# A graph network's last normalisation stage: three lags in place of two, rings of three and four slots, early residual loads

**Trace summary.** The page is one execution under the profiler, slowest core; times in us unless marked ns, Lnnn a source line. Parts: engine busy times, 40 slices in busy tenths (PEclk is TensorE's granted clock), DMA queues, the critical chain, the costliest instruction groups (busy, mean ns, idle before and its releaser), DMA issues.

```text
span 5211.6 us, 34801 instructions
## 1 busy us (share of the span) xinstructions
PE 1623.8 (31%) x8230; PEld 1362.0 (26%) x8230; DVE 2747.6 (53%) x5257; ACT 995.9 (19%) x1421; POOL 3068.9 (59%) x2679
## 2 busy tenths in 40 slices
PE   0116341333444522522504255688000055200000
PEld 0016341222333411421503234577000033200000
DVE  7771266571114677003656700377788255777355
ACT  0003110111222210211201022355114022233000
POOL 2777677777741257776787777322047777067422
PEclk9999996776676555555958677776555566555555
DMA  3131211003555421122110045554145611000233
GB/s 131 25 128 40 73 31 27 19 15 126 179 186 203 185 83 29 32 57 59 30 27 16 15 153 196 213 205 174 42 144 171 214 23 24 0 13 16 75 120 115
DMA packets 176244, 471.12 MB, mean 90 GB/s; under 512 B 57175, under 2 KB 73696, under 8 KB 176113
## 3 DMA queue, kind: packets, MB, share of 16 engines
q1 hardware_dynamic: 92912, 388.55, 21.0%
q0 software_dynamic: 83200, 81.09, 7.9%
HBM read 257.09 MB, written 220.92 MB: 92 GB/s over the span
## 4 chain that ended last, share of the span: by engine, by line
POOL 39%; DVE 21%; issue 14%; PE 10%; DMA 9%; ACT 4%; SPq 2%; DVEq 1%; ACTq 0%; POOLq 0%
POOL arena L654 24%; POOL corr_dram L683 9%; PE ps L1017 7%; DVE arena L1312 6%; POOL agg_dram L699 5%; DVE pool_b L1312 3%; DVE pool_a L1312 3%; DVE scratch L1321 2%; PE ps L1140 2%; DMA agg_dram<-arena 2%; DVE small L1321 2%; POOL small L709 1%; DMA pool_b<-in_x 1%; DMA pool_a<-in_x 1%; DMA pool_a<-gat_table 1%
## 5 line engine op out<-in xcount | busy, mean ns | idle before, releaser
L683 POOL DMA_INDIRECT corr_dram<-arena,out_i x800 | 874.2, 1093 | 262.7 <-issue 262.7
L1312 DVE TENSOR_TENSOR arena<-arena 128x40 f32<-128x40 f32 (+5 forms) x551 | 328.4, 615 | 1263.9 <-ACT arena L727 1167.9
L709 POOL TENSOR_TENSOR small<-small,power 128x20 f32<-128x20 f32 x60 | 211.5, 3526 | 819.6 <-DVEq L1306 819.6
L727 ACT ACTIVATE tr<-ps 128x256 f32<-128x256 f32 (+1 forms) x760 | 383.0, 510 | 1525.0 <-PE ps L1054 854.9
L654 POOL DMA_INDIRECT arena<-pair_dram,pair_i x400 | 458.7, 1147 | 162.4 <-issue 127.4
L654 POOL DMA_INDIRECT arena<-point_dram,src_i x200 | 236.4, 1182 | 263.9 <-DMA point_dram<-pool_b 203.3
L699 POOL DMA_INDIRECT agg_dram<-arena,out_i x200 | 242.8, 1214 | 222.9 <-DVEq L1306 159.6
L1312 DVE TENSOR_TENSOR pool_b<-pool_b 128x128 f32<-128x128 f32 (+1 forms) x1275 | 317.1, 290 | 22.2
L654 POOL DMA_INDIRECT arena<-in_x,dst_i x200 | 203.8, 1019 | 151.0 <-DVEq L1306 90.4
L1017 PE MATMUL ps<-base_w,tr 128*128 128x256 f32 x800 | 233.2, 438 | 103.3 <-ACT tr L727 103.3
L654 POOL DMA_INDIRECT arena<-point_dram,dst_i x200 | 224.3, 1121 | 60.9 <-issue 60.9
(11 more groups left out here) (291 smaller groups left out, 4858.7 us busy)
## 6 DMA issues: line engine op xcount, KB each, us to landing
arena<-corr_dram SPq DMA_DIRECT2D x80, 640.0 KB, 6.6
corr_dram<-pool_a SPq DMA_DIRECT2D x40, 640.0 KB, 8.3
u_dram<-arena SPq DMA_DIRECT2D x40, 640.0 KB, 3.0
r_dram<-arena SPq DMA_DIRECT2D x40, 640.0 KB, 4.8
pair_dram<-arena SPq DMA_DIRECT2D x20, 820.0 KB, 3.5
corr_dram<-arena,out_i POOLq DMA_INDIRECT x800, 2.1
xc_dram<-arena SPq DMA_DIRECT2D x20, 640.0 KB, 6.5
pool_a<-u_dram SPq DMA_DIRECT2D x20, 640.0 KB, 5.2
```

The source lines that it names most:

```text
L683: gp.indirect_dma_start(corr_dram[d], bass.IndirectOffsetOnAxis(ap=out_i[d][0:P, t:t + 1], axis=0), G[d][:, t, 0:D], None, bounds_check=li ...
L709: GP.tensor_tensor(small[0:P, 4 + s, :], small[0:P, 2 + s, :], power[0:P, 1:2].broadcast_to([P, CN]), ALU.pow).then_inc(ph["rstd"], 1)
L727: return A.activation(dst, src, ACT.Copy)
L1312: link(V.tensor_tensor(o, x, y, op), w)
```

**Old kernel.**

| what | us |
|---|---|
| median of 3 executions (lowest, highest) | 5217.06 (5216.11, 5222.61) |
| profiled execution, its span | 5213.33, 5211.6 |
| last scatter's issue ends; first load of the last stage is issued | 4888.49; 4889.66 |
| last stage, VectorE busy, ScalarE busy, GpSimd's powers | 185.8, 25.4, 70.5 |
| VectorE waits in it for GpSimd, for ScalarE | 81.1, 32.0 |
| one 128x1280 operation of VectorE, one 128x20, one power of GpSimd | 1.49, 0.18, 3.53 |
| last multiply starts, ends | 5204.18, 5205.67 |

**Reference program.**

```python
def _layernorm(x, axis=-1, eps=1e-05):
    m = jnp.mean(x, axis=axis, keepdims=True)
    v = jnp.var(x, axis=axis, keepdims=True)
    return (x - m) / jnp.sqrt(v + eps)
...
    x = _layernorm(x + _L0_gnn_ref(x, edge_index, edge_weight, ...), axis=-1)
    x = _layernorm(x + _L1_gnn_ref(x, edge_weight1, edge_index, node_vec1, ...), axis=-1)
    return x
```

**Change tried.** The last stage of SyncE, ScalarE and VectorE is written out chunk by chunk, with no loop. VectorE's pass c now does the sum of chunk c, the final multiply of chunk c-2 and the variance of chunk c-1. The residual has a ring of four slots, three of them in `scratch`; `agg_dram`'s chunks and the outputs have rings of three, and the squares keep two. The first three residual chunks are issued before the wait for the scatter. From then on each step of SyncE issues the loads of chunk c, then waits for the output of chunk c-2 and stores it. GpSimd's code is as before.

```diff
-        FIN = sems("fin", ("w", "sq", "var", "rstd", "rows"), ("load", "store"))
+        FIN = sems("fin", ("w", "sq", "var", "rstd", "rows"))
+        s_fin_load = [sem(f"s_fin_load{k}") for k in range(3)]
+        s_fin_store = [sem(f"s_fin_store{k}") for k in range(3)]
...
-        f_x, f_5, f_q, f_o = ([area((2 * k + s) * CN * D, CN, D) for s in range(2)] for k in range(4))
+        f_x = [unit(scratch[0:P, k * CN * D:(k + 1) * CN * D]) for k in range(3)] + [area(0, CN, D)]
+        f_5 = [area((1 + k) * CN * D, CN, D) for k in range(3)]
+        f_o = [area((4 + k) * CN * D, CN, D) for k in range(3)]
+        f_q = [area((7 + k) * CN * D, CN, D) for k in range(2)]
...
         def sp_final(sp):
             ph = FIN
+
+            def load_x(c):
+                if c >= 4:
+                    sp.wait_ge(ph["rows"], c - 3)
+                sp.dma_start(flat(f_x[c % 4]), chunk(x0_dram, c, D, CN)).then_inc(s_fin_load[c % 3], 16)
+
+            def load_5(c):
+                if c >= 3:
+                    sp.wait_ge(ph["w"], c - 2)
+                sp.dma_start(flat(f_5[c % 3]), chunk(agg_dram, c, D, CN)).then_inc(s_fin_load[c % 3], 16)
+
+            for c in range(3):
+                load_x(c)
             sp.wait_ge(HE["scattered"], 16 * TE)
-            for s in range(2):
-                load(s, s)
-            with sp.Fori(0, NCHUNK // 2 - 1) as it:
-                for s in range(2):
-                    hold(sp, "sp", ph["rows"], it * 2 + s + 1)
-                    load(s, it * 2 + s + 2)
-                    store(s, it * 2 + s)
...
+            for c in range(NCHUNK + 2):
+                if c < NCHUNK:
+                    load_5(c)
+                    if c >= 3:
+                        load_x(c)
+                if c >= 2:
+                    sp.wait_ge(ph["rows"], c - 1)
+                    for rows, tile in outer_parts(out, flat(f_o[(c - 2) % 3]), c - 2, D, CN):
+                        sp.dma_start(rows, tile).then_inc(s_fin_store[(c - 2) % 3], 16)
+            for c in range(NCHUNK - 3, NCHUNK):
+                sp.wait_ge(s_fin_store[c % 3], 32 * (c // 3 + 1))
...
         def act_final(act):
-            steps(act, NCHUNK, lambda it, s, c: act_square(act, FIN, "w", "sq", c + 1, f_q[s], f_x[s]))
+            for c in range(NCHUNK):
+                act.wait_ge(FIN["w"], c + 1)
+                if c >= 2:
+                    act.wait_ge(FIN["var"], c - 1)
+                A.activation(f_q[c % 2], f_x[c % 4], ACT.Square).then_inc(FIN["sq"], 1)
...
-            pipelined(dve, NCHUNK, 1, final)
+            def summed(c):
+                x, mean = f_x[c % 4], small[0:P, 0, :]
+                dve.wait_ge(s_fin_load[c % 3], 32 * (c // 3 + 1))
+                tt(x, x, cols(scale[:, c * CN:(c + 1) * CN]), ALU.mult)
+                tt(x, x, f_5[c % 3], ALU.add)
+                center(x, mean, CN)
+                done(ph["w"])
+
+            def variance(c):
+                v = small[0:P, 2 + c % 2, :]
+                dve.wait_ge(ph["sq"], c + 1)
+                red(v, f_q[c % 2])
+                ts(v, v, 1.0 / D, 1e-5, ALU.mult, ALU.add)
+                done(ph["var"])
+
+            def normed(c):
+                dve.wait_ge(ph["rstd"], c + 1)
+                if c >= 3:
+                    dve.wait_ge(s_fin_store[c % 3], 32 * (c // 3))
+                tt(f_o[c % 3], f_x[c % 4], cols(small[0:P, 4 + c % 2, :]), ALU.mult)
+                done(ph["rows"])
+
+            for c in range(NCHUNK + 2):
+                if c < NCHUNK:
+                    summed(c)
+                if c >= 2:
+                    normed(c - 2)
+                if 0 <= c - 1 < NCHUNK:
+                    variance(c - 1)
+                reset()
```

More of the change, by code:

```diff
@@ L585, in sp_final @@
             ph = FIN
-            sp.wait_ge(HE["scattered"], 16 * TE)
[L588 to L595, removed]
-            for s in range(2):
-                load(s, s)
-            with sp.Fori(0, NCHUNK // 2 - 1) as it:
-                for s in range(2):
-                    hold(sp, "sp", ph["rows"], it * 2 + s + 1)
-                    load(s, it * 2 + s + 2)
-                    store(s, it * 2 + s)
[L603 to L606, removed]
+            def load_x(c):
[8 more added lines that the diff above has]
+                load_x(c)
+            sp.wait_ge(HE["scattered"], 16 * TE)
+            for c in range(NCHUNK + 2):
[9 more added lines that the diff above has]
+                sp.wait_ge(s_fin_store[c % 3], 32 * (c // 3 + 1))
         @block.sync
@@ L2200, in _ @@
             ph = FIN
[L2202 to L2219, removed]
-            pipelined(dve, NCHUNK, 1, final)
-            reset()
+            def summed(c):
[25 more added lines that the diff above has]
+                reset()
             reset()
```

**Forecast.** Transfers were to bound the last stage: 26.3 us to normed(0), 17 periods of 15.4 us (262), 14.6 for two chunks and 5.9 tail make 308.8 us against 321.9, 13 us less: 5204 us, range 5188 to 5217.

**Effect.** Run time stayed within half a per cent, up by 0.26%.

| what | before | after |
|---|---|---|
| median of 20 executions, us (lowest, highest) | 5215.59 (5208.67, 5228.38) | 5228.51 (5222.42, 5243.76) |
| profiled execution, its span | 5213.33, 5211.6 | 5222.42, 5220.7 |
| last stage: first load after the scatter to the end | 321.9 | 336.8 |
| VectorE waits in the stage: for transfers after the first load, for GpSimd, for ScalarE | 0, 81.1, 32.0 | 121.3, 7.6, 0 |
| mean share of the 16 DMA engines, 4960 to 5060 us | 0.40 | 0.35 |

The kernel became slower: ratio 1.0026, 95% interval 1.0020 to 1.0032, that is 13 us. The stage itself is 14.9 us longer in the trace. (The profiled execution was the fastest of its 20, and its stage began at 4883.86 us; code ahead of the stage, which no version changes, let it begin anywhere from 4883.9 to 4902.3 us in the profiles of this case. So stages are compared by their own length.)

What follows compares the result with a forecast made beforehand.

Steps and rivals of the forecast that it cites:

- The main cause: Last stage: loads of chunk c stand behind the store of chunk c-3 in SyncE's queue, so transfers enter the loop.
- the two old waits: VectorE's waits in each last-stage chunk, some 1.6 us for ScalarE's squares and 4.13 us for GpSimd's power; both go.
- The prediction's aside: Last stage, if transfers kept up: a chunk would take about 9.5 us and the stage lose 100 us.
- The direction: Whole kernel: 13 us less, 5204 us; chances 0.58 faster, 0.32 within 0.2%, 0.10 slower.
- one term: Last-stage burst with the store ahead of the loads: 7.2 us from issue to both loads landed.
- the rest of the period: Each last-stage chunk, besides the burst: 0.1 us signal, 6.27 us summed, 1.8 us normed with its signals.
- the first chunk's final multiply: Start of the last stage: normed(0) ends 26.3 us after the scatter, three chunks running from loads already issued.
- the last two chunks with the tail: End of the last stage: 14.6 us for two chunks still waiting for GpSimd, then the old tail of 5.9 us.
- the first load released VectorE: Start of the last stage: the first load lands in about 4.2 us in place of 5.54.
- The rival that the prediction named: Last stage: a store ahead delays the loads' landing to 8.4 us; period 16.6 us, about 5224 us; chance 0.10 for slower.

**Why the prediction was wrong.**

**The main cause, forecast rightly.** The kernel became 13 us slower because VectorE lost its old waits and got longer ones: in each of 17 chunks it waited 7.1 us for the chunk's loads, which SyncE issues behind the store of an earlier chunk. The period, the time from one chunk to the next, rose from 15.52 to 17.01 us. That is 25 us over 17 chunks, of which a quicker start and end of the stage gave back some 10. The prediction said that the two old waits would go and that the transfers would enter the loop, because VectorE makes the data of that store less than one pass before it wants those loads. That is what happened: VectorE's waits for GpSimd and ScalarE fell from 113 us to 7.6 us, and 121 us of waits for loads came instead.

That it is the moment of the request, and not the number of slots or the written-out code, one edit shows. With nothing changed but the loads issued one step of SyncE's loop earlier, the kernel took 5112.7 us in place of 5228.5, the period fell from 17.01 to 10.22 us, and no wait for transfers was left after the first chunk's. The transfers' rate was no limit either: the mean share of the DMA engines rose from 0.35 to 0.57 there. Three slots were enough; SyncE's program order did not use them. The prediction's aside that the stage would lose 100 us if transfers kept up held as well: that kernel was 102.6 us faster than the kernel before (5215.3 us beside it).

**The direction, forecast wrongly.** The prediction was 13 us faster, at 5204 us; the kernel became 13 us slower, outside the range given. The step that failed is the size of one term: "With the store ahead, I estimate 7.2 us from issue to both loads landed". It measured 9.16 us in one chunk of the trace, counted from the first issue of the burst (a chunk's store and the two loads behind it), and some 8.9 us in the mean (17.01 less 8.1 for the rest of the period). The period was to be 15.4 us and was 17.01; 17 x 1.6 = 27 us turns the forecast of 5204 us into 5231, near the 5228.5 measured. Every other term held to about 1 us or better: the rest of the period took 8.1 us (8.2 forecast), the first chunk's final multiply ended 27.3 us after the first load (26.3 forecast), the last two chunks with the tail took 20.3 us (20.5 forecast), and the first load released VectorE after 4.41 us (4.2 forecast).

**Why that term was too small.** It was read from a burst of the kernel before, which began with the loads, as the time at which that burst ended; a burst that begins with the store was taken to end at the same moment. It does not. (The reading itself was a little short: the last transfers of that burst run to 5057.8 us, 7.6 us after its first issue. Its loads had landed after 6.6 us.) With the loads issued ahead of the store at the same moment of the pass, they released VectorE after 6.77 us, the period was 14.75 us and the kernel took 5189.1 us, so the order inside the burst alone is worth 2.3 us a chunk. Without the last 13 rows of each store the period was 16.32 us: about 0.7 us come from that small second piece, and about 1.6 us from the 560 KB of the first.

Most of the delay passes on SyncE, and the prediction had no term of its own for that. In one chunk of each trace, behind the store the residual's load, the last of the burst, went out 2.08 us after the first issue and landed 7.08 us later; ahead of the store it went out after 0.40 us and landed 6.37 us later. So 1.7 us of the difference are the two issues of the store and a first load whose issue took 1.21 us, and 0.7 us the landing. How much would be left if those issues were short, no run shows. The Trainium skill's page DMA: Bandwidth & Descriptors, section Queues, rings and completion order, says that on each of the 16 engines the descriptors of one issuing engine are consumed in ring order. The traces agree as far as they go: the residual landed 6.4 us after its issue ahead of the store, 7.1 us behind it, 7.3 us behind its first piece alone, and 10.3 us behind a store sent as one transfer of 125 rows. In the transfers' own view the burst begun with the store lasts 8.4 us, not 6.8, with a dip to 90 GB/s and a tail under 60 GB/s; without the 13 rows the dip stopped at 230 GB/s and the tail was half as long. What makes the rest of the tail was not settled.

**The rival that the prediction named.** It was that a store ahead of the loads could delay them to 8.4 us and bring a period of 16.6 us and 5224 us. That is what came, and somewhat more. To end slower had been given one chance in ten, with no row behind that figure; no row of the kernel before showed a load queued behind a store in this stage.

**What to carry to other kernels.**

A ring of slots gives no lead by itself: what counts is the point in the issuing engine's program at which a load stands, and which wait stands ahead of it. Here a load for chunk c behind the wait for output c-3 left 1.7 us of work to cover a landing of 9 us, and the same load one step earlier, with the same slots, made the kernel 2% faster than the kernel before (5112.7 us against 5215.3). When a burst's landing time enters a loop, take it from a burst in the same order, and count from its first issue: loads behind a store released VectorE 2.4 us later than loads ahead of it, and 1.7 us of that passed before the last load was even issued.

**What the runs showed of the hardware that was not expected.**

A store of 125 rows in one transfer was slower than two of 112 and 13: the period rose from 17.01 to 19.24 us, and in the last 4.4 us of a burst (that store and the two loads behind it) the engines were 0.2 to 0.3 busy, mostly at 128 GB/s or less. The Trainium skill's page DMA: Bandwidth & Descriptors, section Why a DMA increments its semaphore by 16 and not by 1, says that a transfer is split over the largest number of engines up to 16 that divides its outermost size; 125 gives 5, and 5/16 is 0.31, which agrees with that stretch. The counts of packets under 512 B agree too, if there is one for each engine of each transfer: a burst had 61 with the store in pieces of 112 and 13 rows (16 + 13 + 16 + 16), 48 without the 13 rows (16 + 16 + 16), and 37 with one store of 125 rows (5 + 16 + 16).

The issue of a transfer on SyncE, 0.3 to 0.5 us as a rule, took 1.20 us for the first load behind the two pieces of the store, and 1.27 us for the second load when the store was one piece of 112 rows. With one store of 125 rows no issue took over 0.45 us, and with the loads ahead of the store none over 0.70 us. Why is open.
